# One plain row pair fewer, another choice of early operands, and written-out orders for the first 48 loads

**Profiler page.** The page is one execution under the profiler, slowest core; times in us unless marked ns, Lnnn a source line. Parts: engine busy times, 40 slices in busy tenths (PEclk is TensorE's granted clock), DMA queues, the critical chain, the costliest instruction groups (busy, mean ns, idle before and its releaser), DMA issues.

```text
span 852.2 us, 18576 instructions
## 1 busy us (share of the span) xinstructions
PE 828.3 (97%) x7384; PEld 716.6 (84%) x7384; DVE 637.5 (75%) x1688; ACT 454.0 (53%) x555; POOL 74.4 (9%) x186
## 2 busy tenths in 40 slices
PE   6799899999999999999999999999999999999996
PEld 5678788888888888888888888888888888888885
DVE  6888865887877777777777777777778777777874
ACT  5787887887444444434444444444454444445443
POOL 5656640000000000000000000000000000000000
PEclk9899999999999999999999999999999999999999
DMA  9789899978998888899888888988888898888881
GB/s 353 272 310 363 315 363 336 377 299 331 394 385 353 355 347 349 341 388 397 347 350 349 352 358 366 399 355 353 345 352 350 372 396 358 349 348 356 335 359 64
DMA packets 50950, 294.93 MB, mean 346 GB/s; under 512 B 5552, under 2 KB 5936, under 8 KB 18096
## 3 DMA queue, kind: packets, MB, share of 16 engines
q1 hardware_dynamic: 50320, 292.71, 86.8%
q10 hardware_dynamic: 544, 1.05, 0.4%
HBM read 285.34 MB, written 8.39 MB: 345 GB/s over the span
## 4 chain that ended last, share of the span: by engine, by line
PE 86%; ACT 4%; DMA 3%; DVE 3%; issue 2%; POOL 1%; SPq 0%; DVEq 0%; POOLq 0%; ACTq 0%
PE ps L1026 75%; PE ps L993 7%; PE ps L974 4%; DMA adj_sb<-in_adj_tiled 3%; ACT stage L849 2%; ACT mask L894 1%; DVE stats L463 0%; DVE mask L500 0%; DVE g L493 0%; ACT t_all L862 0%; ACT g L854 0%; POOL bound_rstd L395 0%; DVE mask L480 0%; ACT g L858 0%; POOL v_sum L418 0%
## 5 line engine op out<-in xcount | busy, mean ns | idle before, releaser
L1026 PE MATMUL ps<-t_all,mask 128*128 128x258 f16 (+1 forms) x4160 | 528.4, 273 | 0.5 <-ACT mask L894 0.5
L1026 PEld LDWEIGHTS ps<-t_all,mask 128*128 128x128 fp8e4 x4160 | 401.4, 97 | 60.4 <-ACT mask L894 0.8
L1026 PE MATMUL ps<-g,mask 128*128 128x258 f16 (+1 forms) x1664 | 250.7, 272 | 0.0
L894 ACT ACTIVATE mask<-adj_sb 128x2048 uint8<-128x2048 int32 x76 | 144.7, 1907 | 110.1 <-PE ps L1026 78.3
L511 DVE TENSOR_TENSOR mask<-mask 128x512 uint16<-128x512 uint16 x208 | 88.3, 424 | 126.3 <-ACT mask L894 120.1
L1026 PEld LDWEIGHTS ps<-g,mask 128*128 128x128 fp8e4 x1664 | 160.6, 97 | 23.2
L894 ACT ACTIVATE mask<-g 128x2048 uint8<-128x2048 int32 x59 | 112.6, 1910 | 121.0 <-PE ps L1026 110.7
L911 ACT ACTIVATE stage<-ps 128x258 f32<-128x258 f32 (+1 forms) x182 | 69.8, 385 | 129.0 <-PE ps L1026 122.1
L974 PE MATMUL ps<-g,mask 128*128 128x258 f16 x1024 | 118.8, 278 | 10.9 <-DVE mask L500 5.2
L974 PEld LDWEIGHTS ps<-g,mask 128*128 128x128 fp8e4 x1024 | 99.6, 98 | 30.3 <-DVE mask L500 6.0
L500 DVE TENSOR_SCALAR mask<-adj_sb 128x2048 uint8<-128x2048 int32 x62 | 76.0, 1225 | 14.7 <-PE ps L1026 6.7
(11 more groups left out here) (104 smaller groups left out, 379.1 us busy)
## 6 DMA issues: line engine op xcount, KB each, us to landing
adj_sb<-in_adj_tiled SPq DMA_DIRECT2D x138, 1024.0 KB, 9.0
g<-in_adj_tiled SPq DMA_DIRECT2D x118, 1024.0 KB, 12.5
rows<-in_x SPq DMA_DIRECT2D x32, 256.0 KB, 9.7
out<-rows SPq DMA_DIRECT2D x31, 256.0 KB, 2.3
t_all<-in_x SPq DMA_DIRECT2D x14, 512.0 KB, 5.0
t_all<-in_x ACTq DMA_DIRECT2D x2, 512.0 KB, 5.4
out<-rows SPq DMA_DIRECT2D x2, 128.0 KB, 1.8
w_a<-in_w SPq DMA_DIRECT2D x1, 128.0 KB, 4.3
```

The costliest lines, as they stand in the source:

```text
L894: nc.scalar.activation(mask[:, halves_of(n)[0], :], adj_at(n), ACT.Tanh, scale=STEEP).then_inc(act_masks, 1)
L1026: done = nc.tensor.matmul(sums, fast_planes(n)[:, plane, c, :], moving, start=pair == 0, stop=pair == PAIRS - 1)
```

**Starting point.**

| what | value |
|---|---|
| median of 3 runs | 852.26 us (851.39 to 852.37) |
| profiled execution, its own time | 854.19 us |
| span of its trace | 852.2 us |
| TensorE (PE) busy | 828.3 us, 97% |
| VectorE (DVE) busy | 637.5 us, 75% |
| ScalarE (ACT) busy | 454.0 us, 53% |
| matmuls | 7384 |
| DMA | 294.93 MB, mean 346 GB/s |
| share of the chain that ended last | PE 86%, ACT 4%, DMA 3%, DVE 3% |

**Reference program.**

```python
h = maximum(layernorm(x), 0)              # x: 8192 x 256, float32
s1 = h @ W1.T + b1;  s2 = h @ W2.T
u = s1 @ w + bw;     v = s2 @ w
att = softmax(where(adj > 0, u[:, None] + v[None, :], -9e15), axis=1)   # adj: 8192 x 8192, int32
prop = att @ h                            # rows without a neighbour take h instead
out = x + 0.5 * prop + 0.5 * h
```

**Modification.** Five plain row pairs in place of six (counted with the four tall ones), so one plain pair and 27 Strassen pairs. The early quads are the last eight (8 to 15) in place of six scattered ones; the first Strassen row pair takes its groups in the order 4 to 7, 0 to 3, and needs the operands of pairs 16 to 31 first. The adjacency loads, the x loads and the work of VectorE, ScalarE and GpSimd for the first 48 loads are written out item by item in place of loops; x loads no longer wait for earlier ones and have a semaphore each; statistics and logit parts of a quad can stand tile by tile. The scratch for a quad's sums leaves out the first rows buffer, so rows of pair 0 can be loaded earlier. For the first two quads TensorE goes through the tiles in the outer loop, and waits for high and low part separately. The constant that shifts the exponents is made on ScalarE instead of GpSimd. Which engine makes which mask is a list.

```diff
-PLAIN_PAIRS = 6
+PLAIN_PAIRS = 5
-EARLY_QUADS = (2, 4, 6, 8, 10, 12)
+EARLY_QUADS = tuple(range(8, 16))
+FIRST_ORDER = (4, 5, 6, 7, 0, 1, 2, 3)
+COLUMNS = ((16, 32), (0, 16))
+ACT_LOADS = (0, 1, 2, 5, 6, 7, 8, 10, 12, 14, 16, 17, 18, 19, 21, 22, 23, 24, 26, 28, 31, 32, 34, 36, 37, 40, 41, 42, 44,
+             46)
...
-        t_quad = rows[:, :, :, :].rearrange("p a b f -> p (a b f)")[:, 0:10 * HALF].rearrange("p (b m c) -> p b m c", b=2, m=5)
+        t_quad = rows[:, 1:4, :, :].rearrange("p a b f -> p (a b f)")[:, 0:10 * HALF].rearrange("p (b m c) -> p b m c", b=2, m=5)
...
-        x_full = [sem(f"x_full{i}") for i in range(4)]
+        x_full = [sem(f"x_full{i}") for i in range(QUADS)]
...
 # SyncE
-            for n in range(LOADS):
-                if n in (1, 2):
-                    sp.wait_ge(x_full[n - 1], 16)
-                    load_x(n + 1)
-                if n >= SLOTS:
...
-                    if n % 2 == 1 and (n + 5) // 2 < QUADS:
-                        load_x((n + 5) // 2)
+            load_adjacency(0)
+            load_x(1)
+            load_x(2)
+            load_adjacency(1)
+            load_adjacency(2)
+            load_x(3)
+            load_x(4)
+            load_adjacency(3)
+            load_x(5)
+            load_adjacency(4)
...
+            load_adjacency(21)
+            load_x(15)
+            load_adjacency(22)
...
 # VectorE
-            for quad in range(2, QUADS):
-                if quad < QUADS - 2:
-                    statistics(quad + 2)
-                    logit_parts(quad + 2)
-                low_parts(quad)
-                if quad - 1 in EARLY_QUADS:
-                    low_quad(quad - 1)
-                for n in (2 * quad, 2 * quad + 1):
-                    if not by_act(n):
-                        make_mask(n)
-                if quad in EARLY_QUADS:
-                    sum_quad(quad)
...
+            low_parts(12)
+            low_quad(11)
+            sum_quad(12)
+            logit_part(15, 2)
+            low_parts(13)
+            low_quad(12)
+            make_mask(27)
+            sum_quad(13)
+            logit_part(15, 3)
+            low_parts(14)
+            low_quad(13)
+            sum_quad(14)
+            make_mask(29)
+            exponent_differences()
+            bound_check()
+            make_mask(30)
+            low_quad(14)
+            sum_quad(15)
+            low_parts(15)
...
 # TensorE, tall_pair
+                if pair < 2 * FINE_QUADS:
+                    for t in range(2):
+                        at = 2 * pair + t
+                        for s in range(2):
+                            pe.wait_ge(e_column_ready, 2 * (pair // 2) + s + 1)
+                            pe.wait_ge(g_ready if s else g_hi_ready, at + 1)
+                            for k in range(BANKS):
...
 # TensorE, product
-                    pe.wait_ge(e_columns_ready, 3 if (group + 1) * GROUP_PAIRS <= COLUMNS[1] else 6)
+                    pe.wait_ge(e_columns_ready, 3 if group * GROUP_PAIRS >= COLUMNS[0][0] else 6)
```

More of the change, by code:

```diff
@@ L101, in by_act, with group_of @@
     def by_act(n):
[L102 to L106, removed]
+        return n in ACT_LOADS if n < FIRST_FAST + GROUPS else (n - FIRST_FAST) % GROUPS in ACT_GROUPS
+    def group_of(row_pair, place):
+        return FIRST_ORDER[place] if row_pair == PLAIN_PAIRS else place
     def converted(n):
@@ L321, in load_rows @@
                     sp.wait_ge(out_stored[pair % 4], pair // 4 * 16)
+                elif pair > 0:
+                    sp.wait_ge(t_ready, len(EARLY_QUADS))
                 sp.dma_start(rows[:, pair % 4, :, :], x_tiles[:, 2 * pair:2 * pair + 2, :])\
@@ new lines, in _ @@
+            load_adjacency(0)
[8 more added lines that the diff above has]
+            load_adjacency(4)
+            load_adjacency(5)
+            load_x(6)
+            load_adjacency(6)
+            load_adjacency(7)
+            load_x(7)
+            load_x(8)
+            load_adjacency(8)
+            load_x(9)
+            load_adjacency(9)
@@ new lines, in _ @@
+            load_adjacency(10)
+            load_adjacency(11)
+            load_x(10)
+            load_adjacency(12)
+            load_adjacency(13)
+            load_x(11)
+            load_adjacency(14)
+            load_adjacency(15)
+            load_x(12)
+            load_adjacency(16)
+            load_rows(0)
+            load_x(13)
+            load_adjacency(17)
+            load_x(14)
+            load_adjacency(18)
+            load_adjacency(19)
+            load_adjacency(20)
+            load_adjacency(21)
@@ new lines, in _ @@
+            load_x(15)
+            load_adjacency(22)
+            load_adjacency(23)
+            load_adjacency(24)
+            load_adjacency(25)
+            load_adjacency(26)
+            load_adjacency(27)
+            load_adjacency(28)
+            load_adjacency(29)
+            load_adjacency(30)
+            load_adjacency(31)
+            load_adjacency(32)
+            load_adjacency(33)
+            load_adjacency(34)
+            load_rows(1)
+            load_adjacency(35)
+            load_rows(2)
@@ new lines, in _ @@
+            load_adjacency(36)
+            load_adjacency(37)
+            store_rows(0)
+            load_rows(3)
+            load_adjacency(38)
+            load_adjacency(39)
+            load_adjacency(40)
+            load_rows(4)
+            store_rows(1)
+            load_rows(5)
+            load_adjacency(41)
+            load_adjacency(42)
+            load_adjacency(43)
+            load_adjacency(44)
+            store_rows(2)
+            load_rows(6)
+            load_adjacency(45)
@@ L364, in _ @@
+            load_adjacency(46)
+            load_adjacency(47)
+            store_rows(3)
+            store_rows(4)
+            load_rows(7)
+            for n in range(TALL + 2 * GROUPS, LOADS):
+                load_adjacency(n)
+                pair = TALL_PAIRS + (n - TALL - GROUPS) // GROUPS
+                if n % GROUPS == 6:
+                    store_rows(pair)
+                if n % GROUPS == 1 and pair + 3 < PAIRS:
+                    load_rows(pair + 3)
             store_row(PAIRS - 1, 1, 2 * PAIRS - 1)
@@ L435, in _ @@
             normalisers(0)
-            exponent_bias()
             logits(0)
@@ L439, in _ @@
             scales(0)
[L440 to L448, removed]
+            normalisers(1)
+            logits(1)
+            normalisers(2)
+            logits(2)
+            shifts(1)
+            scales(1)
+            shifts(2)
+            scales(2)
+            normalisers(3)
+            logits(3)
+            shifts(3)
+            scales(3)
+            normalisers(4)
+            shifts(4)
+            logits(4)
+            normalisers(5)
+            scales(4)
+            shifts(5)
+            logits(5)
+            normalisers(6)
+            scales(5)
+            shifts(6)
+            logits(6)
+            normalisers(7)
+            scales(6)
+            logits(7)
+            normalisers(8)
+            shifts(7)
+            logits(8)
+            scales(7)
+            shifts(8)
+            normalisers(9)
+            shifts(9)
+            scales(8)
+            logits(9)
+            normalisers(10)
+            shifts(10)
+            scales(9)
+            normalisers(11)
+            logits(10)
+            shifts(11)
+            scales(10)
+            logits(11)
+            normalisers(12)
+            scales(11)
+            shifts(12)
+            logits(12)
+            normalisers(13)
+            scales(12)
+            logits(13)
+            normalisers(14)
+            shifts(13)
+            shifts(14)
+            normalisers(15)
+            logits(14)
+            scales(13)
+            shifts(15)
+            scales(14)
+            logits(15)
+            scales(15)
         @block.vector
@@ L471, in logit_parts, with logit_part @@
             def logit_parts(quad):
+                for t in range(QUAD):
+                    logit_part(quad, t)
+            def logit_part(quad, t):
                 half = quad % 2
                 dve.wait_ge(mean_var_done, quad * QUAD + QUAD)
+                if quad == 0:
+                    dve.wait_ge(a2_ready, 1)
+                else:
+                    dve.wait_ge(v_part_ready, quad * QUAD - QUAD + t + 1)
                 if quad >= 2:
                     dve.wait_ge(v_sum_ready, quad - 1)
[L477 to L482, removed]
+                dve.scalar_tensor_tensor(out=v_dump[:, t, :], in0=x_tile(quad * QUAD + t), scalar=mean_var[:, half, t, 0:1],
+                                         in1=a2, op0=ALU.max, op1=ALU.mult, accum_out=v_part[:, half, t:t + 1])\
+                   .then_inc(v_part_ready, 1)
             def low_tile(at):
@@ L508, in sum_planes @@
                     dve.wait_ge(mask_free, last_in_place_of(n) + 1)
-                if n < FIRST_FAST + SLOTS:
+                if n < FIRST_FAST + SLOTS and first == 0:
```

(383 more changed lines are left out.)

165 lines of the change are left out of this document (66 added, 99 removed).

**After the run.** Run time went down by 1.1%.

The kernel after the change takes 842.69 us (median of 4 runs, 839.53 to 845.35), the kernel before 852.32 us (851.39 to 852.67). The ratio is 0.9887, with a 95% interval of 0.9852 to 0.9922: 9.6 us faster. The spans of the two traces differ by a little more, 841.0 against 852.2 us, because the traced execution of the kernel before took 854.19 us, 1.9 us over the median.

A forecast was written before the change was run, and what follows sets the result against it. The prediction took TensorE to set the time: 852.3 us less 3.5 us for the dropped plain pair and 10 us returned in the first stage, 13.5 us together, gives 838.8 us, between 831 and 848.

The forecast's parts named there:

- One row pair fewer among the plain ones, 3.5 us: Plain row pairs on TensorE: one pair goes from 256 plain matmuls to 224, 32 x 0.1106 us, called certain.
- Half comes back, 10 us: Tall stage: of 20 us of mask waits and low-clock matmuls, half returns, 10 us; about 10 more are start.
- the prediction's ten by 10 us: Kernel start: ten matmuls by 10 us, cited for about 10 us going to first loads and first operands.
- VectorE is already 87% busy, so not all returns: At 60 to 80 us: VectorE 87% busy, DMA at 0.99, more early sums, so not all 20 us expected.
- The way to a slower kernel: First Strassen row pair: late VectorE operands, none of 20 us back, 8 us new waits, 856.8 us; chance of slower 0.06.

**Why the prediction came out near, and where it failed.**

**Main cause of the measured outcome.** The kernel became 9.6 us faster because TensorE no longer stands still in the tall stage, which ended at 128.9 us and not at 143.0; with the sixth plain pair put back, the row loads and stores around it spaced wider and the rest of the change kept, the kernel still took 839.3 us against 852.9 before in the same round of runs. The gain was then cut by a new wait: with nothing changed but that the loads of rows 6 to 8 stand behind adjacency loads 51 to 53 on the DMA queue, and one store earlier, the kernel took 835.4 us and not 842.7.

**One row pair fewer among the plain ones, 3.5 us.** Right as a size: 32 matmuls fewer at 110.6 ns. With the queue mended the kernel with one plain row pair (835.4 us) beat the one with two (839.3 us) by 3.8 us. As the change stands, none of that showed: the wait that cost about 7 us stands in the same place.

**"Half comes back, 10 us."** Of 30 us without a matmul at full rate the prediction took 10 as the start, 20 as waste, and half of the waste as gain. The gain was mis-sized: 14.15 us came back between the traces. The split was off too: the tall matmuls need 113 us at 110.6 ns and end at 128.9, so 15.6 us and not 10 belong to the start. In the kernel after, the first tall matmul begins at 12.97 us (the matmuls before it, which the prediction's ten by 10 us are, work on the weights or warm up), and until 23.2 us TensorE waits 1.9 us for g; behind that it has no wait in the tall stage.

**"VectorE is already 87% busy, so not all returns."** This reason was wrong. VectorE went to 18.5 of 20 us at 60 to 80 us, ScalarE to 17.5, and the tall stage had no gap from 23.2 us on. A good part of what TensorE had paid for there was order. These are waits of the kernel before, from 5 to 145 us:

```profile
DVE g L493 <- ACT g L858: 15.5, 8, 4.3
ACT e_all L838 <- POOL v L422: 11.5, 7, 4.2
```

VectorE waited 15.5 us for ScalarE's high parts and ScalarE 11.5 us for GpSimd's logits, and masks stood behind those steps in the fixed order; after the change these waits are 0.5 and 2.5 us. Reordering the three loops simply, and nothing else, brought back 6.2 us of the tall stage; loading x earlier alone, 3.8; both together, 8.6, and a time of 845.1 us. The other 5.6 us came from the rest of the change, mostly before 40 us, and were not separated.

**The way to a slower kernel: nothing returns in the tall stage, and late operands at the first Strassen pair bring 8 us of new waits.** The first half did not happen. The second came near in size and place: 7.1 us at 170 to 200 us, of which 4.9 are waits, half of them at the first Strassen pair and half at the first load of the second. Its cause was wrong. VectorE was not late with operands: with the same work and the row loads moved, it was 95% busy and TensorE ran through. The row loads waited on the DMA queue for stores that took 9.5 and 10.5 us to land; for 9.0 and 9.6 us of that nothing was issued, with loads 45 to 49 next in the list, and no adjacency arrived for VectorE to turn into masks. The prediction names what moves earlier in the queue's list, not what blocks in it.

So 838.8 us was near 842.7 partly by luck, because two errors offset each other: a gain 4 us too small, and no term for the new wait of 7 us, which stood only in the other branch.

TensorE's granted clock took part in both. In the kernel before it was 0.66 at 30 to 40 us, in the kernel after 1.00. And in the kernel after, 12 matmuls after the first wait kept the full clock, 12 after the last did not (start us, us, what, the wait before):

```profile
175.20 1.52 PE L1445 MATMUL ps<-t_all,mask 128*128 128x258 f16 x12 [2.31 <-DVE mask L618]
...
187.45 2.59 PE L1445 MATMUL ps<-t_all,mask 128*128 128x258 f16 x12 [2.43 <-DVE mask L618]
```

From 188 to 191 us the granted clock was 0.50, the lower of its two levels (1.2 GHz), and from 192 us it was full again (2.4 GHz) with TensorE at work all the while. The Trainium skill, "TensorE: Matmul & The Clock Gate", Part 1 (the HAM clock gate), says that the default state is throttled and that activity releases the throttle; this trace agrees with the release, by the 0.50 and the full clock behind it. The waits were 4.9 us; of the other 2.2 us, 1.65 lie in the 24 matmuls from 187.45 us on, which began at the lower level: the next one started 4.33 us after the first of them, from 175.20 us on 2.68 us after.

**What to carry to other kernels.**

An instruction list that is written out must be read for the first item that can block, on the DMA queue as on an engine: a load that waits for a store's landing holds back every load behind it, so it belongs behind loads that are already free to go. A gap on the busiest engine with busy helpers behind it is not yet a lack of helper time: look first at which finished work stands behind an unfinished step in a fixed order. And when a change gains in one stage, run the part that moves another stage by itself, since its loss can hide in the sum.

**What the hardware showed beyond expectation.**

A store of 256 KB lands in 2.3 us in the median of the kernel after, but the four between 140 and 200 us, issued among adjacency loads of 1 MB on the same queue, took 9.5 to 10.7 us; in the kernel before those of that stretch took 5.0 to 7.6 us, and with the row loads moved behind free adjacency loads 3.9 to 13.4 us, at a time of 835.4 us in all. What makes them slow there was not tested. The Trainium skill, "DMA: Bandwidth & Descriptors", section "Two DMAs through the same engine are not ordered", tells authors to let the issuing engine wait on the first DMA's semaphore before it issues a dependent one. Its case is a DMA that reads what an earlier one writes; here a load overwrites what a store reads. This kernel waits in that way, and the trace shows the price: 9.0 and 9.6 us in which the issuing engine sends nothing else.

The spread of the runs shrank with the wait: 839.53 to 845.35 us with it, 835.25 to 836.81 us in three without it. That the wait's length sets the spread fits this, but was not shown.
